# Two batches instead of one in a round of the engines' loops, with the fifteenth batch written out

## The chip, the cores and the metric

The kernel runs on one core of a Trainium2 chip. Its five engines are TensorE (PE in the profile, its weight loads PEld), VectorE (DVE), ScalarE (ACT), GpSimd (POOL) and SyncE (SP, which issues most transfers). Each engine runs a program of its own and waits for the others through semaphores. The metric is the device time of one execution in microseconds (us); the median over three runs stands for the kernel.

## The reference

The input `x` has 16 batches of 512 tokens with 256 features. Each batch is normalised and goes through two branches whose results are added to `x`: an mLSTM block and an RWKV channel mix.

```python
xn = _layernorm(x)
x = x + mlstm(xn) + ffn(xn)
# mlstm: 8 heads of 64, state carried from token to token within a batch
x_t, r_t = up_l(layernorm(xn)), up_r(layernorm(xn))
x_c = silu(causal_conv(x_t))
q, k, v = W_q x_c, W_k x_c / 8, W_v x_t
i, f = soft_cap(W_i x_c), soft_cap(W_f x_c);  o = sigmoid(W_o x_t)
c_t = fe * c_{t-1} + ie * v k^T;  n_t = fe * n_{t-1} + ie * k
h = o * (c_t q) / max(n_t . q, 1)
out = W_down((headnorm(h) + W_skip x_c) * silu(r_t)) + b_down
# ffn: r * (W_v relu(W_k mix_k)^2), r = sigmoid(W_r mix_r), mix = token shift
```

Only tokens of one batch depend on each other; the state is cleared between batches.

## The kernel before, in words

A first block loads the weights, transposes them and splits each into a high and a low part, so that a product in full precision is three TensorE matmuls (lines 749 to 751 and 827 to 829). The main block then has one function per engine. In each of them `body(b, last)` is one batch: two halves `h` of 256 tokens, each of two tiles `c` of 128 tokens. A half has a back part, which turns queries, keys and values into the output of its own tokens (`scores`, `from_state`, `numerators`, `state_update`, then `gt_transposes` and `down`), and a front part, which prepares the next half (`conv`, `ffn_k`, `ffn_r`, `gates`, `heads`, `cols`). The front of a half is put between the back pieces of the half before, by hand, in `half_end`.

The order on each engine is the order in which the code is written. Results go from TensorE to the other engines through a ring of four PSUM banks (`ring`), two banks for scores (`sc_ps`) and two for numerators (`num_ps`); `take` and `filled` wait on a bank's semaphores. The values that a wait compares with are worked out from the batch number by `ring_use`, `sc_use` and `tile_of`; in a loop the batch number is a register of the engine, and in written-out code it is a constant.

TensorE, ScalarE, GpSimd and VectorE each have their own loop of 15 rounds over `body(b, False)`, with no barrier between the engines, and then `body(15, True)`, which makes no front for a next batch in its second half. SyncE has no loop; its 16 batches are written out.

```python
            with nc.Fori(0, B - 1, engines=[pe.engine], hint_back_edge=True) as b:
                body(b, False)
            body(B - 1, True)
```

A batch on TensorE begins with `tokens` for `r` (line 827, weights `wr`) and ends with `cols` (line 818, a transpose of `rows_aw`) and the 12 matmuls of `down` (lines 749 to 751 with `wd`). A batch on VectorE begins with `reset_state` (lines 1432 and 1434) and ends with `result` (line 1531). On ScalarE it begins with `tile_decays` (line 1121) and on GpSimd with `mask` (line 1200).

Of the kernel before, what the change touches and what calls it, by code (L numbers as in the profile page):

```python
# [71 lines left out]
def mlstm_rwkv_block(nc, x, ln_g, ln_b, mh_g, mh_b, W_up_l, b_up_l, W_up_r, b_up_r, W_down, b_down,  # L72
# [9 lines left out]
    B, S, D = x.shape  # L82
# [4 lines left out]
    KD, KP = D // T, P // T  # L87
    HALF = 2 * T
    HALVES = S // HALF
    PAIRS = H // 2  # L90
    HW = HD + 1
    assert HALVES == 2 and D == 256 and P == 512 and HID == 512 and HD == 64 and H == 8

# [4 lines left out]
    with keep:  # L98
        def sb(name, shape, dt=F32, stack=keep):
            return stack.enter_context(nc.sbuf_tensor(name, shape, dt))  # L100
# [9 lines left out]
        def halves(name, shape):  # L110

            return sb(name + "_hi", shape, F32R), sb(name + "_lo", shape, F32R)
# [453 lines left out]
        def flat(a):  # L566
            return a.rearrange("p k t -> p (k t)")

        conv_act = [flat(xc_whole[:, 2 * j:2 * j + 2, :]) for j in range(2)]
        q_t = sb("q_t", [T, PAIRS, HALF])  # L570
        k_t = sb("k_t", [T, PAIRS, HALF])
        q_dec = sb("q_dec", [T, PAIRS, T])
        k_w = sb("k_w", [T, HID])

        th_r = k_w
        dec = [sb(f"dec{c}", [T, 2, PAIRS, T]) for c in range(2)]
        g_all = sb("g_all", [T, PAIRS, HALF])
        rows_dram = nc.dram_tensor("row_scratch", [2, H, HALF], F32, kind="Internal").ap()
# [5 lines left out]
        gt = halves("gt", [T, KP, T])  # L584
        state = sb("state", [T, PAIRS, HW])
        carry = sb("carry", [T, PAIRS])
# [137 lines left out]
        def _(pe):  # L724
# [227 lines left out]
            def body(b, last):  # L952
                kind = "last" if last else "body"
                for h in range(2):
                    n = b * 2 + h
                    front = not (last and h == 1)
                    for c in range(2):
                        if c == 1:
                            tokens(kind, b, h, c, "o", xa_t[h], wo, KD)
                        tokens(kind, b, h, c, "r", xa_t[h], wr, KD)  # L960
                        tokens(kind, b, h, c, "v", xa_t[h], wv, KD)
                        tokens(kind, b, h, c, "skip", xc, ws, KP)
                        if c == 1 and front:
                            transposes_x(kind, b, h + 1, n + 1)
                        scores(b, h, c)
                        from_state(b, h, c)
                        k_tokens(kind, b, h, c)
                        numerators(kind, b, h, c)
                        if not (h == 1 and c == 1):
                            state_update(kind, b, h, c)  # L970
                    half_end(kind, b, h, n)

            first_front()
            pe.wait_ge(buffers_ready, 1)
            with nc.Fori(0, B - 1, engines=[pe.engine], hint_back_edge=True) as b:
                body(b, False)
            body(B - 1, True)

# [2 lines left out]
        def _(act):  # L981
# [108 lines left out]
            def front_heads(kind, b, r, use, j):  # L1090

                dst, bias = (q_t, q_bias) if use == "q" else (k_t, k_bias)
                bank, emptied = filled(kind, b, (f"{use}{j}", r, 0))
                for m in range(2):
                    ins = nc.scalar.activation(dst[:, 2 * j + m, :], bank[:, m * HALF:(m + 1) * HALF],
                                               ACT.Identity, bias=bias[:, 2 * j + m:2 * j + m + 1])
                ins.then_inc(emptied, 1)
# [34 lines left out]
            def body(b, last):  # L1132
                kind = "last" if last else "body"
                for h in range(2):
                    n = b * 2 + h
                    front = not (last and h == 1)
                    for c in range(2):
                        tile_decays(b, h, c, n)
                    for c in range(2):
                        tile_gates(kind, b, h, c)  # L1140
                    if front:
                        front_x(kind, b, h + 1, n + 1, (h + 1) % 2)
                        front_mix_prev(kind, b, h + 1, n + 1)
                        front_mix_high(kind, b, h + 1, n + 1)
                    if front:
                        front_conv(kind, b, h + 1, n + 1)
                    gt_copy(kind, b, h, 0)
                    if front:
                        front_relu(kind, b, h + 1)
                        front_conv_high(n + 1)  # L1150
                        front_ffn(kind, b, h + 1, n + 1)
                        front_rest(kind, b, h + 1, n + 1)
                    gt_copy(kind, b, h, 1)
                    if front:
                        front_heads(kind, b, h + 1, "k", 1)
# [7 lines left out]
            front_ffn("first", 0, 0, 0)  # L1163
            front_rest("first", 0, 0, 0)
            front_heads("first", 0, 0, "k", 1)
            with nc.Fori(0, B - 1, engines=[act.engine], hint_back_edge=True) as b:
                body(b, False)
            body(B - 1, True)

# [2 lines left out]
        def _(pool):  # L1172
# [99 lines left out]
                        front_add(kind, b, h + 1, (h + 1) % 2)  # L1272

            front_first()
            with nc.Fori(0, B - 1, engines=[pool.engine], hint_back_edge=True) as b:
                body(b, False)
            body(B - 1, True)

# [2 lines left out]
        def _(dve):  # L1281
# [261 lines left out]
            def body(b, last):  # L1543
                kind = "last" if last else "body"
                reset_state(b)
                for h in range(2):
                    n = b * 2 + h
                    front = not (last and h == 1)
                    h2 = (h + 1) % 2
                    used = [0]  # L1550
                    link = front_link(n + 1, used)
                    if front:
                        x_stats(dve, n + 1)
                    for c in range(2):
                        if c == 1:
                            add_bias(kind, b, h, 1, "o")
                        add_bias(kind, b, h, c, "r")
                        v_copy(kind, b, h, c)
                        if c == 1 and front:
                            x_normalise(kind, n + 1)  # L1560
                        q_decayed(kind, b, h, c)
                        skip(kind, b, h, c)
                        if c == 0:
                            weigh_scores(b, h, 0)
                            silu_r(b, h, 0)
                            k_weighted(kind, b, h, 0)
                            gate_skip(b, h, 0)
                        else:
                            silu_r(b, h, 1)
                            weigh_scores(b, h, 1)  # L1570
                            k_weighted(kind, b, h, 1)
                            if front:
                                x_low(kind, b, h + 1, n + 1, h2)
                                mix(kind, b, h + 1, n + 1, h2)
                        if c == 0:
                            decay_state(b, h, 0)
                        gate_heads(b, h, c)
                        if c == 1:
                            if front:
                                mix_low(n + 1, 0)  # L1580
                                mix_low(n + 1, 1)
                            if h == 0:
                                decay_state(b, 0, 1)
                            gate_skip(b, h, 1)
                        if c == 0:
                            update_state(b, h, 0)
                        head_stats(b, h, c)
                    if front:
                        conv_silu(n + 1)
                    gt_low(kind, b, h, 0)  # L1590
                    if front:
                        conv_low(n + 1)
                        add_bias(kind, b, h + 1, 0, "o")
                    result(kind, b, h, 0)
                    if h == 0:
                        update_state(b, 0, 1)
                    if front:
                        front_gates(kind, b, h + 1, n + 1, h2, link)
                        front_end(kind, b, h + 1, n + 1, lambda: gt_low(kind, b, h, 1))
                        assert used[0] == FRONT_STEPS, used  # L1600
                    else:
                        gt_low(kind, b, h, 1)
                    result(kind, b, h, 1)
# [19 lines left out]
            add_bias("first", 0, 0, 0, "o")  # L1623
            front_gates("first", 0, 0, 0, 0, link)
            front_end("first", 0, 0, 0, lambda: None)
            with nc.Fori(0, B - 1, engines=[dve.engine], hint_back_edge=True) as b:
                body(b, False)
            body(B - 1, True)

# [27 lines left out]
```

## Time and profile before

| | us |
|---|---|
| median of 3 runs (1629.78 to 1630.64) | 1630.35 |
| profiled execution, its own time | 1629.9 |
| its span in the profile | 1628.1 |
| PE busy | 1598.7 |
| DVE busy | 1222.9 |
| POOL busy | 1020.7 |
| ACT busy | 761.3 |

The span goes from the first to the last recorded instruction, and the execution's own time is 1.8 us more. A busy time is the union of an engine's instructions; register, branch and semaphore instructions are not in it, but the view of one source line lists them, with a small q behind the engine's name, since the engine's sequencer runs them.
### The profile page before, as it was taken

To read this page: it belongs to the slowest core of one execution; us is meant where nothing else is said; L and a number is where in the kernel's file an instruction comes from. 1 tells how busy PE (TensorE), PEld (TensorE's weight loads), DVE (VectorE), ACT (ScalarE), POOL (GpSimd) and SP (SyncE) were. 2 spreads that over 40 slices of the span, in tenths; PEclk is the share of its full clock that TensorE was granted. 3 is DMA by queue.
4 is the path that set the end of the run, shared out by engine and by line. 5 is a ranking of instruction groups with operands and counts; after the bars stand their busy time and mean duration, and the time that the engine had idled before them with its cause. 6 is when DMAs were issued, how large, how long until landed. Compare 5 with 4: busy or idle time off the path is not lost.

```text
span 1628.1 us, 37005 instructions
## 1 busy us (share of the span) xinstructions
PE 1598.7 (98%) x12792; PEld 1461.2 (90%) x12792; DVE 1222.9 (75%) x2833; ACT 761.3 (47%) x1793; POOL 1020.7 (63%) x1506
## 2 busy tenths in 40 slices
PE   7899999999999999999999999999999999999996
PEld 5789999999999999999999999999999999999995
DVE  4577777887777787777787777787777778777774
ACT  3444445444355445445445444544445544444541
POOL 6166656675656676666666665666565667565665
PEclk9999999999999999999999999999999999999997
DMA  7011111011111101112101111101111101111110
GB/s 239 24 38 50 45 52 52 23 39 49 45 52 52 37 25 52 49 45 52 50 13 51 49 45 52 52 20 42 49 45 52 52 30 32 49 46 51 53 35 19
DMA packets 112395, 77.60 MB, mean 48 GB/s; under 512 B 7904, under 2 KB 108640, under 8 KB 112368
## 3 DMA queue, kind: packets, MB, share of 16 engines
q1 hardware_dynamic: 109392, 76.99, 17.2%
q10 hardware_dynamic: 2976, 0.27, 0.1%
q8 instruction: 14, 0.23, 0.1%
q14 instruction: 13, 0.11, 0.0%
HBM read 68.33 MB, written 8.91 MB: 47 GB/s over the span
## 4 chain that ended last, share of the span: by engine, by line
PE 95%; POOL 1%; DVE 0%; issue 0%; ACT 0%; POOLq 0%; DVEq 0%; ACTq 0%
PE ring L749 15%; PE ring L750 14%; PE ring L751 14%; PE ring L827 9%; PE ring L828 9%; PE ring L829 9%; PE num_ps L875 7%; PE sc_ps L843 4%; PE num_ps L865 3%; PE ring L852 2%; PE sc_ps L885 2%; PE ring L896 2%; PE ring L743 2%; PE ring L798 1%; PE ring L796 1%; PE ring L818 0%
## 5 line engine op out<-in xcount | busy, mean ns | idle before, releaser
L1121 ACT ACTIVATE dec<-dec,cols_aw 128x128 f32<-128x128 f32 x512 | 156.7, 391 | 87.8 <-DMA dec<-row_scratch 85.5
L1200 POOL TENSOR_SCALAR_AFFINE_SELECT dec<-dec 128x1024 f32<-128x1024 f32 x64 | 70.8, 1106 | 172.6 <-ACT dec L1121 172.6
L1206 POOL TENSOR_TENSOR sr<-sr,mhg_all 128x512 f32<-128x512 f32 x64 | 86.2, 1346 | 135.2 <-DVE sk L1455 135.2
L749 PE MATMUL ring<-xc_hi,wk_hi 128*128 128x256 f32 x512 | 147.2, 288 | 0.0
L751 PE MATMUL ring<-xc_hi,wq_lo 128*128 128x256 f32 x512 | 144.7, 283 | 0.0
L749 PE MATMUL ring<-xc_hi,wq_hi 128*128 128x256 f32 x512 | 144.7, 283 | 0.0
L750 PE MATMUL ring<-xc_lo,wk_hi 128*128 128x256 f32 x512 | 144.7, 283 | 0.0
L750 PE MATMUL ring<-xc_lo,wq_hi 128*128 128x256 f32 x512 | 144.7, 283 | 0.0
L751 PE MATMUL ring<-xc_hi,wk_lo 128*128 128x256 f32 x512 | 144.5, 282 | 0.0
L1129 ACT ACTIVATE k_w<-sr 128x512 f32<-128x512 f32 x64 | 39.9, 623 | 209.6 <-DVE sr L1440 209.6
L1192 POOL TENSOR_TENSOR base<-base,xa 128x512 f32<-128x512 f32 x32 | 41.6, 1299 | 140.4 <-DVE xa L1420 140.4
L875 PE MATMUL num_ps<-v_sb,dec 128*128 128x65 f32 x1024 | 121.4, 272 | 0.0
L875 PEld LDWEIGHTS num_ps<-v_sb,dec 128*128 128x128 f32 x1024 | 119.4, 192 | 0.0
L1236 POOL TENSOR_TENSOR mh_sc<-mh_sc,minus_half 128x8 f32<-128x8 f32 x64 | 109.8, 1715 | 5.0
L1482 DVE TENSOR_TENSOR dec<-sc_ps,dec 128x512 f32<-128x512 f32 x128 | 82.4, 686 | 30.6 <-PE sc_ps L843 30.6
L829 PE MATMUL ring<-ws_hi,xc_lo 128*128 128x512 f32 x256 | 99.6, 389 | 0.0
L827 PE MATMUL ring<-ws_hi,xc_hi 128*128 128x512 f32 x256 | 99.6, 389 | 0.0
L828 PE MATMUL ring<-ws_lo,xc_hi 128*128 128x512 f32 x256 | 99.6, 389 | 0.0
L750 PEld LDWEIGHTS ring<-xc_lo,wk_hi 128*128 128x128 f32 x512 | 98.0, 191 | 0.0
L751 PEld LDWEIGHTS ring<-xc_hi,wq_lo 128*128 128x128 f32 x512 | 97.9, 191 | 0.0
L749 PEld LDWEIGHTS ring<-xc_hi,wk_hi 128*128 128x128 f32 x512 | 97.9, 191 | 0.0
L749 PEld LDWEIGHTS ring<-xc_hi,wq_hi 128*128 128x128 f32 x512 | 97.9, 191 | 0.0
(246 smaller groups left out, 5591.5 us busy)
## 6 DMA issues: line engine op xcount, KB each, us to landing
dec<-row_scratch SPq DMA_DIRECT2D x128, 256.0 KB, 4.2
g_all<-row_scratch SPq DMA_DIRECT2D x64, 256.0 KB, 4.0
xin<-in_L_attn_x_dram SPq DMA_DIRECT2D x32, 256.0 KB, 2.7
out_dram<-base SPq DMA_DIRECT2D x64, 128.0 KB, 2.0
stage<-in_L_attn_W_q_dram SPq DMA_DIRECT2D x1, 1024.0 KB, 7.3
stage<-in_L_attn_W_k_dram SPq DMA_DIRECT2D x1, 1024.0 KB, 9.9
stage<-in_L_attn_W_v_dram SPq DMA_DIRECT2D x1, 1024.0 KB, 6.6
stage<-in_L_attn_W_o_dram SPq DMA_DIRECT2D x1, 1024.0 KB, 8.9
```

What stands on the lines that cost most here:

```text
L749: pe.matmul(dst, w[0], act[0], start=first, stop=False, skip_group_check=True)
L750: pe.matmul(dst, w[0], act[1], start=False, stop=False, skip_group_check=True)
L751: return pe.matmul(dst, w[1], act[0], start=False, stop=last, skip_group_check=True)
L827: pe.matmul(bank, lhs[0], w[0][:, k, :], start=k == 0, stop=False)
L828: pe.matmul(bank, lhs[0], w[1][:, k, :], start=False, stop=False)
L829: mm = pe.matmul(bank, lhs[1], w[0][:, k, :], start=False, stop=k == nk - 1)
L875: mm = pe.matmul(num_ps[:, i, j * HW:(j + 1) * HW], dec[c][:, i, j, :], v_sb[:, hd * HW:(hd + 1) * HW], start=False, stop=True, skip_group ...
L1121: ins = nc.scalar.activation(dec[c][:, j, i, :], dec[c][:, j, i, :], ACT.Exp, scale=-1.0, bias=cols_aw[:, c, hd:hd + 1])
L1200: nc.gpsimd.affine_select(out=d, in_=d, compare_op=ALU.is_ge, fill=0.0, base=0, pattern=[[0, H], [1, T]], channel_multiplier=-1).then_inc( ...
L1206: nc.gpsimd.tensor_tensor(sr[c][:], sr[c][:], mhg_all[:], ALU.mult).then_inc(gain_ready, 1)
L1236: link(nc.gpsimd.tensor_tensor(rstd, q, minus_half[:], ALU.pow))
L1482: nc.vector.tensor_tensor(dec[c][:, j], sc_ps[:, j, :].rearrange("p (i t) -> p i t", i=PAIRS), dec[c][:, j], ALU.mult).then_inc(sc_emptied ...
```

## The change

The loops of TensorE, ScalarE, GpSimd and VectorE run 7 rounds of two bodies each in place of 15 rounds of one. Batch 14, the fifteenth, is written out behind the loop with constant batch numbers, and batch 15 follows as before. SyncE's program is the same.

```diff
@@ -87,6 +87,7 @@
     HALVES = S // HALF
+    PAIRED = (B - 1) // 2
     PAIRS = H // 2
@@ -972,7 +973,10 @@
             first_front()
             pe.wait_ge(buffers_ready, 1)
-            with nc.Fori(0, B - 1, engines=[pe.engine], hint_back_edge=True) as b:
+            with nc.Fori(0, PAIRED, engines=[pe.engine], hint_back_edge=True) as r:
+                body(r * 2, False)
+                body(r * 2 + 1, False)
+            for b in range(2 * PAIRED, B - 1):
                 body(b, False)
             body(B - 1, True)
...
```

The same four lines stand in place of the loop's head in the functions of ScalarE, GpSimd and VectorE.

TensorE's program where a batch of the loop ends, before: the last matmuls of `down`, the register of the batch number, the branch, and the first matmuls of the batch behind the loop.

```order
L751 MATMUL ring<-wd_hi,gt_lo 128x256
L975 REGISTER_ALU
L975 COMPARE_AND_BRANCH
L827 MATMUL ring<-wr_hi,xa_t_hi 128x512
L828 MATMUL ring<-wr_lo,xa_t_hi 128x512
```

The same place now, between the two bodies of a round (the lines of the code are one further down).

```order
L752 MATMUL ring<-wd_hi,gt_lo 128x256
L729 ISA
L828 MATMUL ring<-wr_hi,xa_t_hi 128x512
L829 MATMUL ring<-wr_lo,xa_t_hi 128x512
L830 MATMUL ring<-wr_hi,xa_t_lo 128x512
```

The branch is gone from this place, and one register instruction (ISA) for a wait's value stands there; the matmuls around it are the same. The branch now stands after the second body, 1160 rows of the listing behind the hint, where it stood 581 rows behind it.

VectorE's program at the same place, before: `result`, the branch, and `reset_state` of the batch behind the loop.

```order
L1428 COPY cols_aw<-ring 128x2x8
L1531 TENSOR_TENSOR base<-ring,base 128x256
L1626 REGISTER_ALU
L1626 COMPARE_AND_BRANCH
L1432 MEMSET state 128x260
L1434 MEMSET state 128x4
```

Now, between the two bodies of a round (lines are ten further down).

```order
L1438 COPY cols_aw<-ring 128x2x8
L1541 TENSOR_TENSOR base<-ring,base 128x256
L1442 MEMSET state 128x260
L1443 REGISTER_ALU
L1444 MEMSET state 128x4
```

VectorE goes from `result` straight to `reset_state` there, without the branch and the hint behind it.

## Rows read from the trace of the kernel before

**Rows 1.** The page: busy time by engine, and the chain by engine.

```profile
PE 1598.7 (98%) x12792; PEld 1461.2 (90%) x12792; DVE 1222.9 (75%) x2833; ACT 761.3 (47%) x1793; POOL 1020.7 (63%) x1506
...
PE 95%; POOL 1%; DVE 0%; issue 0%; ACT 0%; POOLq 0%; DVEq 0%; ACTq 0%
```

**Rows 2.** Busy time by stretch, each from one `cols` (line 818) to the next.

```profile
core 0: us, PE busy (x) PEld busy (x) DVE busy (x) ACT busy (x) POOL busy (x), PEclk, DMA share, GB/s
131.28:179.55 48.27, 48.23 (x387) 44.38 (x386) 36.93 (x85) 23.14 (x55) 31.13 (x46) 1.00 0.16 44
...
276.36:324.89 48.53, 48.53 (x403) 44.87 (x402) 38.23 (x89) 23.21 (x55) 30.98 (x46) 1.00 0.17 44
1486.65:1534.93 48.28, 48.24 (x387) 44.37 (x387) 36.91 (x85) 23.14 (x55) 31.11 (x46) 1.00 0.16 44
1534.93:1583.58 48.65, 48.63 (x403) 44.90 (x402) 38.41 (x89) 23.29 (x55) 30.88 (x46) 1.00 0.15 40
```

**Rows 3.** Line 975, the loop on TensorE's sequencer: ns min/median/max, first and last start.

```profile
L975 PEldq BRANCH_PREFETCH_HINT  x15: 31/31/45, 81.5 to 1438.0; - x15
L975 PEldq FUSED_REGOPS  x15: 50/50/50, 81.6 to 1438.0; - x15
...
L975 PEldq COMPARE_BRANCH  x15: 88/228/257, 179.1 to 1534.5; - x15
```

**Rows 4.** Timeline of PE where the first round ends.

```profile
181.22 0.28 PE L751 MATMUL ring<-wd_hi,gt_lo 128*128 128x256 f32 x1
181.33 0.40 PE L827 MATMUL ring<-wr_hi,xa_t_hi 128*128 128x512 f32 x1
181.57 0.40 PE L828 MATMUL ring<-wr_lo,xa_t_hi 128*128 128x512 f32 x1
```

**Rows 5.** Timeline where the second round ends, two of PE's rows.

```profile
276.36 0.31 PE L818 MATMUL ring<-ident,rows_aw 40*128 40x40 f32 x2
...
278.14 0.40 PE L827 MATMUL ring<-wr_hi,xa_t_hi 128*128 128x512 f32 x1
```

**Rows 6.** Timeline of PE where the loop is left, the same two instructions.

```profile
1534.93 0.31 PE L818 MATMUL ring<-ident,rows_aw 40*128 40x40 f32 x2
...
1536.71 0.40 PE L827 MATMUL ring<-wr_hi,xa_t_hi 128*128 128x512 f32 x1
```

**Rows 7.** DMA queues from 60 to 170 us: packets, MB, share.

```profile
q8 instruction: 7, 0.11, 0.5%
```

**Rows 8.** DMA queues from 170 to 1530 us, all of them.

```profile
q1 hardware_dynamic: 90496, 58.97, 16.1%
q10 hardware_dynamic: 448, 0.23, 0.1%
q14 instruction: 3, 0.02, 0.0%
```

**Rows 9.** DMA queues from 1530 us to the end.

```profile
q8 instruction: 6, 0.10, 0.4%
q14 instruction: 6, 0.05, 0.2%
```

**Rows 10.** Timeline of ACT in the last batch, `tile_decays`.

```profile
1584.42 1.27 ACT L1121 ACTIVATE dec<-dec,cols_aw 128x128 f32<-128x128 f32 x4
1587.96 1.28 ACT L1121 ACTIVATE dec<-dec,cols_aw 128x128 f32<-128x128 f32 x4 [2.27 <-issue]
```

**Rows 11.** Timeline of DVE from the end of the second round.

```profile
278.93 0.28 DVE L1432 MEMSET state<- 128x260 f32 x1 [0.17 <-issue]
...
283.86 0.69 DVE L1451 TENSOR_TENSOR sk<-ring,bs_all 128x512 f32<-128x512 f32 x1 [1.36 <-PE ring L829]
284.94 1.29 DVE L1482 TENSOR_TENSOR dec<-sc_ps,dec 128x512 f32<-128x512 f32 x2 [0.39 <-PE sc_ps L843]
...
287.11 0.69 DVE L1472 TENSOR_TENSOR k_w<-ring,cols_aw 128x512 f32<-128x512 f32 x1
```

**Rows 12.** Timeline of PE and of POOL in the same batch.

```profile
288.00 0.69 PE L885 MATMUL sc_ps<-v_sb,k_w 128*64 128x65 f32 x16
...
279.80 1.11 POOL L1200 TENSOR_SCALAR_AFFINE_SELECT dec<-dec 128x1024 f32<-128x1024 f32 x1 [4.57 <-ACT dec L1121]
```

More of the change, by code:

```diff
@@ L1165, in _ @@
             front_heads("first", 0, 0, "k", 1)
-            with nc.Fori(0, B - 1, engines=[act.engine], hint_back_edge=True) as b:
+            with nc.Fori(0, PAIRED, engines=[act.engine], hint_back_edge=True) as r:
+                body(r * 2, False)
+                body(r * 2 + 1, False)
+            for b in range(2 * PAIRED, B - 1):
                 body(b, False)
@@ L1274, in _ @@
             front_first()
-            with nc.Fori(0, B - 1, engines=[pool.engine], hint_back_edge=True) as b:
+            with nc.Fori(0, PAIRED, engines=[pool.engine], hint_back_edge=True) as r:
+                body(r * 2, False)
+                body(r * 2 + 1, False)
+            for b in range(2 * PAIRED, B - 1):
                 body(b, False)
@@ L1625, in _ @@
             front_end("first", 0, 0, 0, lambda: None)
-            with nc.Fori(0, B - 1, engines=[dve.engine], hint_back_edge=True) as b:
+            with nc.Fori(0, PAIRED, engines=[dve.engine], hint_back_edge=True) as r:
+                body(r * 2, False)
+                body(r * 2 + 1, False)
+            for b in range(2 * PAIRED, B - 1):
                 body(b, False)
```

## The prediction

> **What bounds the kernel now.** I began with the page. PE is busy 98% of the span and the chain that ended last is 95% PE [rows 1], so only what moves PE's instructions moves the time. The second view cuts the run into halves of a batch, from one `cols` to the next [rows 2]. The reader should look at the first column and at PE's busy time beside it: a half that ends within a batch lasts 48.27 us with 48.23 busy, and a half that contains the jump back lasts 48.53 us with 48.53 busy. PE has at most 0.04 us of idle time in either. The difference of 0.26 us is 16 matmuls more (403 against 387), not the jump.
>
> The third view is the branch itself. COMPARE_BRANCH takes 228 ns at the median, and the hint and one register instruction behind it 31 and 50 ns [rows 3], together 0.31 us a round on PE's sequencer. Do the matmuls feel it? In the timeline the last matmul ahead of the first jump starts at 181.22, and the first two behind it at 181.33 and 181.57 [rows 4]: no hole. The sequencer ran the branch at 179.1 [rows 3], 2.2 us before the first matmul behind it started, so the jump lies under matmuls that were already queued.
>
> The last view is the loading of code. From 60 to 170 us, the first pass through the loop, q8 brings 7 blocks of 16 KB [rows 7]. From 170 to 1530 us it brings none [rows 8], and from where the loop is left it brings 6 more [rows 9]. q8 is thus TensorE's queue by its timing: the body of one batch, at most 7 blocks or 0.11 MB, is loaded once and kept for 14 rounds. q14, the other engines' queue, brings 3 blocks in that long stretch, which I put to SyncE, the engine without a loop.
>
> **The change part by part.**
>
> *The matmuls.* The listing shows the same matmuls in the same order; no wait between engines is added. 0.
>
> *Eight jumps fewer.* Before, 14 of 15 rounds jump back; now 6 of 7 do. To price a jump on the path I compare the same two instructions with it and without it. From `cols` to the first matmul of the next batch the second round takes 278.14 - 276.36 = 1.78 us with the jump [rows 5], and leaving the loop takes 1536.71 - 1534.93 = 1.78 us without it [rows 6]. So a jump costs 0.00 and eight fewer give 0. The cover is the 2.2 us by which the sequencer is ahead. If that cover were gone, the 0.31 us would be gained eight times, 2.5 us: that is the bound on the gaining side. VectorE's own jump shows as 0.17 us ahead of the memset [rows 11]; VectorE then idles 1.36 us before the skip product because PE's result isn't there, so 8 x 0.17 = 1.4 us of VectorE's time turn into more waiting, 0 on the path.
>
> *Code that may be loaded again.* Two bodies are at most 14 blocks on TensorE, 0.22 MB. Whether as much is kept, the trace doesn't show; it shows only that 7 are. If it isn't kept, every round loads its blocks again, while it runs. The price of that I take from the first round, which had to load them: the half from 131.28 to 179.55 lasts 48.27 us, and the same half of a later round, with all code there, 48.28 us [rows 2]. Loading straight ahead is free to within 0.01 us a half, at most 0.14 us over the 14 batches of the loop.
>
> *The jump back to a block that isn't there.* This is the open cost: 6 jumps go to the loop's head, and if the head was given up, it must come again. If it is asked for while the last block still runs, it is as free as loading straight ahead. If it is asked for only when the branch wants it, the nearest row is ScalarE's: in the last batch, behind the loop, its second four `dec` activations start with 2.27 us of idle time that waits for nothing but issue [rows 10], where the loop ran all eight as one piece, and q14 loads blocks in this stretch [rows 9]. I read this as a block that came late. Against it stands PE's lead of 2.2 us, so the low bound is 2.27 - 2.2 = 0.1 us a jump. A TensorE block is twice as large, 16 KB against 8 KB [rows 9]; with twice the wait the high bound is 4.54 - 2.2 = 2.3 us. Six jumps then cost 0.6 to 14 us. I take 0, for this reason: when the loop ran for 14 rounds, q8 never loaded the block behind it [rows 8], although loading straight ahead brings blocks before they are needed (the first round didn't wait for them); those behind the loop come from 1530 us on [rows 9]. So the hint at the loop's head steers what is loaded next, to the head and not past the branch, and a steered load is early enough.
>
> The Trainium skill, "Runtime: NRT & Kernel Launch", section Instruction fetch mechanics, speaks against the change: prefetch is purely sequential, an engine keeps two blocks, and a taken branch to a target outside this window forces a fetch before execution can go on. This trace doesn't agree on the window, since 7 blocks stayed through 14 jumps with 0 loads [rows 7, 8]. By the rule the sum would be the first rival's. The same page's Terms give TensorE's instruction memory as up to 128 KiB, which would be 8 blocks; no run here shows that yet, and by it two bodies would not stay.
>
> *The other engines.* VectorE, ScalarE and GpSimd get bodies of twice the size too. If VectorE's head came late by the same 2.27 us, it could use up its idle time of 1.36 and 0.39 us [rows 11] and the 0.20 us between the end of `k_w` (287.11 + 0.69 = 287.80) and the state update that needs it at 288.00 [rows 11, 12]: 1.95 us. PE would lose 0.3 us a jump, 2 us in all. GpSimd has 4.57 us of waiting at its head [rows 12], so nothing there. I take 0, by the same steering.
>
> *Leaving the loop.* It now happens ahead of batch 14 in place of batch 15. The half behind it took 48.65 us where others take 48.53 [rows 2], a cost of 0.12 us that moves and isn't added. ScalarE's late block may now fall on a place with less slack: 0 to 2.3 us, once. I take 0.1.
>
> *Sum.* 1629.9 (the profiled execution's own time) + 0 - 0 + 0 + 0.1 = 1630.0. The median of the runs stands 0.45 us above that execution, so as a median I expect 1630.4 us.
>
> **The rivals.** A difference of 0.2%, 3.3 us, is about what a measurement of this kernel can tell from no change.
>
> *A late head on TensorE, slower.* The place is the branch at the end of a round; the price is 0.1 to 2.3 us a jump, in the middle 1.2, six times 7 us: 1637.5, with 14 us at the upper end, 1644. It decides when the head comes more than 0.55 us too late (6 x 0.55 = 3.3). For it speaks that the trace holds no jump to a block that had been given up, and ScalarE's 2.27 us; against it the missing load past the branch and the lead of 2.2 us. Chance 0.20; of this I give 0.03 to prices that stay within 0.2%. The Trainium skill's rule of the two blocks, named above, is this rival; the trace bears it out in no row so far.
>
> *The jumps did cost, faster.* If each saved jump gave its 0.31 us the time would be 1630.4 - 2.5 = 1628, still within 0.2%; it would take more than 0.41 us a jump to leave it. Against it stand the equal 1.78 us and 48.53 of 48.53 us busy. Chance 0.05, of which 0.03 is over 0.2%.
>
> *Both bodies are kept, no change.* Then the loop loads nothing again; the time is the same 1630.4. Chance 0.10. It differs from the forecast only in the count of code blocks.
>
> *The forecast*: code is loaded again but in time, and one late block may cost up to 2.3 us, 1630 to 1633. Chance 0.65.
>
> **How the numbers follow.** Within 0.2%: 0.65 + 0.10 + 0.03 + 0.02 = 0.80. Slower: 0.17. Faster: 0.03. The likeliest case has the range 1629.5 to 1633 for itself. For 8 in 10 I take 1629 to 1638: the low end leaves out part of the second rival, the high end the upper half of the first.
>
> **What would show it.** Right: a half with the jump lasts 48.53 us, and so does the one with the seam between two bodies; from `cols` to the next batch's first matmul it is 1.78 us at all seams; q8 brings some 13 or 14 blocks a round, around 100 in all, where it brought 14; PE's busy time stays at 1598 to 1600. Wrong: a hole on PE, ended by issue, ahead of the first matmul of the first body in a round, six times, with the halves 0.5 us or more longer there; or VectorE's memset late by over 2 us and the state update behind it waiting. If the hole is on PE, the steering by the hint is the step that failed; if PE waits for VectorE there, it is the 1.95 us of slack. If batch 14 alone is longer, it is the term for leaving the loop.

## The result: slower by 0.6%, and the profile after

The changed kernel takes 1639.1 us (median of 6 runs, 1634.5 to 1647.3) beside 1630.1 us for the kernel before: a ratio of 1.0061, interval 1.0049 to 1.0073. It is slower by 9 us, just outside the range of 1629 to 1638. The profiled execution of the change is the slowest of its six, 1647.3 us with a span of 1645.5. A second trace, taken later, is an ordinary one (1637.4 us, span 1635.7); both are used below. Lines of the code are one further down on PE than before, four on ACT, seven on POOL and ten on DVE.

The page after: busy time, the queue of TensorE's code, and the first row of the chain by engine.

```profile
PE 1602.1 (97%) x12792; PEld 1461.2 (89%) x12792; DVE 1239.0 (75%) x2833; ACT 759.9 (46%) x1793; POOL 1018.1 (62%) x1506
...
q8 instruction: 112, 1.84, 0.5%
...
PE 79%; DVE 7%; DMA 5%; ACT 3%; issue 1%; SPq 1%; POOL 1%; POOLq 0%; DVEq 0%; ACTq 0%
```

Against [rows 1], PE has the same 12792 matmuls, but the chain is 79% PE in place of 95%, and DVE, DMA, ACT and SyncE's sequencer (SPq) have come into it. q8 brings 112 blocks of code. The queues from 170 to 1530 us, where q8 was absent before [rows 8]:

```profile
q8 instruction: 97, 1.59, 0.5%
q14 instruction: 40, 0.33, 0.1%
```

These 1360 us are 6.9 rounds of 197 us, so 97 blocks are 14 a round: with two bodies nothing of TensorE's code stays from one round to the next. Does the jump cost? The loop on PE's sequencer, and the seam at 470 us in the timeline of PE (compare [rows 3, 5]):

```profile
L976 PEldq BRANCH_PREFETCH_HINT  x7: 36/36/45, 80.3 to 1260.3; - x7
...
L976 PEldq COMPARE_BRANCH  x7: 88/432/474, 275.2 to 1454.6; - x7
```

```profile
470.37 0.31 PE L819 MATMUL ring<-ident,rows_aw 40*128 40x40 f32 x2
...
472.15 0.40 PE L828 MATMUL ring<-wr_hi,xa_t_hi 128*128 128x512 f32 x1
```

The branch takes 432 ns in place of 228, but from `cols` to the next batch's first matmul it is 1.78 us, as before, here and at every other seam of the trace. The branch is not where the time went. The stretches show where it did; each goes from one `cols`, called the mark below, to the next.

```profile
core 0: us, PE busy (x) PEld busy (x) DVE busy (x) ACT busy (x) POOL busy (x), PEclk, DMA share, GB/s
524.39:572.67 48.28, 48.24 (x387) 44.39 (x386) 37.05 (x85) 23.11 (x55) 30.95 (x46) 1.00 0.16 45
572.67:621.21 48.54, 48.54 (x403) 44.87 (x403) 38.22 (x89) 23.19 (x55) 31.10 (x46) 1.00 0.16 44
621.21:670.58 49.37, 48.29 (x387) 44.37 (x386) 37.67 (x85) 23.14 (x55) 31.09 (x46) 1.00 0.17 45
670.58:719.47 48.89, 48.60 (x403) 44.87 (x403) 38.64 (x89) 23.26 (x55) 30.89 (x46) 1.00 0.18 45
470.37:524.39 54.02, 50.65 (x403) 46.07 (x402) 42.10 (x89) 23.21 (x55) 31.16 (x46) 0.97 0.15 41
```

The first two rows are as before [rows 2]. The third has 1.09 us more than a half of 48.28, all of it idle time of PE. Over the trace, 14 of the halves are longer by 0.1 to 1.1 us, 6.4 us in all, and two, behind the jumps at 470 and 865 us, by 5.5 and 6.5 us. Seven of the 14 are the second halves of the rounds' second batches (4.7 us), the others stand mostly behind the jumps. What PE waits for, in the table of waits (us in total, times, longest):

```profile
PE sc_ps L886 <- DVE k_w L1482: 8.1, 12, 1.5
PE ring L744 <- DVE xa L1317: 7.7, 3, 3.1
```

Before, the first of these rows is missing, and the second has one wait of 2.6 us, at the start of the program. PE now waits in `state_update` for `k_w`. Back along the chain, ACT in the half from 572.67, which lost nothing, and in the half from 621.21, which lost 1.09 us:

```profile
578.44 2.45 ACT L1125 ACTIVATE dec<-dec,cols_aw 128x128 f32<-128x128 f32 x8 [2.48 <-DMA dec<-row_scratch]
580.79 0.61 ACT L1133 ACTIVATE k_w<-sr 128x512 f32<-128x512 f32 x1
...
628.83 2.45 ACT L1125 ACTIVATE dec<-dec,cols_aw 128x128 f32<-128x128 f32 x8 [4.33 <-DMA dec<-row_scratch]
631.19 0.61 ACT L1133 ACTIVATE k_w<-sr 128x512 f32<-128x512 f32 x1
```

The decays of the second tile start 5.77 us behind the mark in the good half and 7.62 us in the bad one, because the transfer that spreads `row_scratch` into `dec` landed later. The tanh of `r` for the first tile (line 1133, into `th_r`, which shares its buffer with `k_w`) stands behind them in ACT's order, though it needs nothing of them. The bad half goes on, DVE first, then POOL and PE:

```profile
631.83 1.25 DVE L1455 SCALAR_TENSOR_TENSOR sr<-k_w,sr 128x512 f32<-128x512 f32 x1 [0.75 <-ACT k_w L1133]
633.21 0.69 DVE L1482 TENSOR_TENSOR k_w<-ring,cols_aw 128x512 f32<-128x512 f32 x1
```

```profile
631.44 1.10 POOL L1207 TENSOR_SCALAR_AFFINE_SELECT dec<-dec 128x1024 f32<-128x1024 f32 x1 [1.99 <-ACT dec L1125]
```

```profile
633.96 0.69 PE L886 MATMUL sc_ps<-v_sb,k_w 128*64 128x65 f32 x16 [1.04 <-DVE k_w L1482]
```

`silu` (line 1455) waits for the tanh, and then takes 1.25 us where it takes 0.68 in the good half, beside the mask that the late decays have pushed next to it. `k_w` follows and PE stands for 1.04 us. And the transfers, from 622 to 629 us:

```profile
q1 hardware_dynamic: 1744, 1.18, 66.5%
q8 instruction: 1, 0.02, 1.1%
...
dec<-row_scratch SPq DMA_DIRECT2D x2, 256.0 KB, 5.4
```

The same two transfers in the good half, from 573 to 580 us:

```profile
dec<-row_scratch SPq DMA_DIRECT2D x2, 256.0 KB, 4.5
```

In the bad half a block of TensorE's code, at 624.16 us, 2.9 us behind the mark, came while `dec` was being spread, and the landing took 5.4 us against 4.5 in the good half, whose block came 4.9 us behind the mark. By the shares of the view from 622 us the one packet of 16 KB took 0.011 x 16 x 7 = 1.2 us, where one of q1's took 0.665 x 16 x 7 / 1744 = 0.043 us.

Behind the jumps the lateness begins a step earlier, with the issuing. SyncE issues two transfers into `g_all` and then the two into the second tile's `dec`. In an ordinary half of the kernel before, and where it has left its loop:

```profile
421.09 1.25 SPq L700 DMA_DIRECT2D g_all<-row_scratch  x2
422.40 1.15 SPq L693 DMA_DIRECT2D dec<-row_scratch  x2
...
1535.77 2.15 SPq L693 DMA_DIRECT2D dec<-row_scratch  x2
```

And in the changed kernel, in the half from 470.37:

```profile
470.75 1.93 SPq L701 DMA_DIRECT2D g_all<-row_scratch  x2
```

A block of TensorE's code came at 1535.59 and at 471.07 us, 0.7 us behind the mark both times, and the pair of issues then under way took 2.15 us in place of 1.15, and 1.93 in place of 1.25. In the half from 470.37 the first issue also came 1.0 us late (0.38 us behind the mark against 0.62 us ahead of it); `dec`'s last transfer was issued 1.7 us late and then landed in 4.6 us, as in a half that loses nothing. At five of the six jumps of this trace that last issue came 0.4 to 1.4 us later than it ever did in the loop before (2.0 to 3.0 us behind the mark against 1.6 at the most). Why an issue takes longer beside a block isn't shown.

### The profile page after: what moved, and what is told of

Same layout as the page of the kernel before. It is cut to its first block, busy times and chain, and to the rows that moved or that the text cites. A ratio compares the mean times of both kernels' runs of the same rounds, so it can differ in the third digit from the quotient of the medians.

```text
span 1645.5 us, 36719 instructions
## 1 busy us (share of the span) xinstructions
PE 1602.1 (97%) x12792; PEld 1461.2 (89%) x12792; DVE 1239.0 (75%) x2833; ACT 759.9 (46%) x1793; POOL 1018.1 (62%) x1506
## 4 chain that ended last, share of the span: by engine, by line
PE 79%; DVE 7%; DMA 5%; ACT 3%; issue 1%; SPq 1%; POOL 1%; POOLq 0%; DVEq 0%; ACTq 0%
PE ring L750 12%; PE ring L751 11%; PE ring L752 11%; PE ring L828 8%; PE ring L829 8%; PE ring L830 8%; PE num_ps L876 5%; PE sc_ps L844 4%; DMA dec<-row_scratch 3%; PE num_ps L866 3%; PE sc_ps L886 2%; PE ring L853 2%; PE ring L744 2%; DMA row_scratch<-row_i 2%; PE ring L897 1%
## 5 line engine op out<-in xcount | busy, mean ns | idle before, releaser
L1199 POOL TENSOR_TENSOR base<-base,xa 128x512 f32<-128x512 f32 x32 | 41.5, 1297 | 140.1 <-DVE xa L1430 140.1
```

## The experiments

**Theory 1**: a block of TensorE's code that falls beside the spreading of the decays makes them late, and with them the tanh, `silu`, `k_w` and the state update. **Theory 2**: the jump to a head that was given up costs TensorE time. **Theory 3**: the doubled loops of the other engines bring their code late.

### Which engine's loop

The loop of seven rounds on TensorE alone, and on the three others alone:

```diff
-            with nc.Fori(0, B - 1, engines=[pe.engine], hint_back_edge=True) as b:
+            with nc.Fori(0, PAIRED, engines=[pe.engine], hint_back_edge=True) as r:
...
```

> Only TensorE's loop makes two batches a round; VectorE, ScalarE and GpSimd keep 15 rounds of one. Theory 1 (a 16 KB block of TensorE's code, loaded while the decays are spread from `row_scratch` into `dec`, makes the second tile's `dec` late; ScalarE's tanh of `r` is queued behind it, and `silu`, `k_w` and the state update follow): TensorE's code is loaded as in the change, so 1634 to 1640 us, with about 110 blocks on q8 and state updates 0.3 us or more late in the halves where a block falls 0 to 4 us behind the mark. Theory 2 (the jump to a head that had been given up costs TensorE time): the same 1634 to 1640, but the time is lost between `cols` and the first matmul of the next batch, which takes more than 1.78 us. Theory 3 (the loss comes from the doubled loops of VectorE, ScalarE and GpSimd, whose code then comes late): 1630, no half longer than 48.6 us.

Measured 1635.0 us, ratio 1.0029 (1.0017 to 1.0040).

> VectorE, ScalarE and GpSimd make two batches a round; TensorE keeps 15 rounds of one. Theory 1: q8 brings nothing between 170 and 1530 us, and q14's 8 KB blocks are half as long and mostly elsewhere, so 1630 to 1631.5 us. Theory 2: 1630. Theory 3: 1636 to 1640, all of the loss.

Measured 1630.3 us, ratio 1.0001 (0.9992 to 1.0011). The waits of the run with TensorE alone, and the code that the run with the others alone loads from 170 to 1530 us:

```profile
PE sc_ps L886 <- DVE k_w L1476: 4.6, 11, 0.8
```

```profile
q14 instruction: 43, 0.35, 0.1%
```

43 blocks of 8 KB on q14 cost nothing by themselves, and in this run PE never waits for `k_w`. Theory 3 falls. TensorE's loop alone gives 5 us of the 9; the rest comes up again with the long halves.

### The two links

On ScalarE the first tile's tanh pair goes ahead of the second tile's decays, in the changed kernel and in the kernel before:

```diff
                     for c in range(2):
                         tile_decays(b, h, c, n)
-                    for c in range(2):
                         tile_gates(kind, b, h, c)
```

> The changed kernel, but ScalarE makes the tanh pair of the first tile before the decays of the second, so that nothing that the first state update needs is queued behind the second tile's late `dec`. Code loads stay as they are. Theory 1: the late state updates go, 1629.5 to 1631.5 us, though `dec` of the second tile still comes late beside a block. Theories 2 and 3: nothing that they name has changed, 1636 to 1640.

Measured 1632.9 us, 1.0019 (1.0009 to 1.0028), over the 1629.5 to 1631.5 of theory 1 and under the 1636 to 1640 of the others.

> The kernel before with the same order on ScalarE, as the control for the run with the changed kernel. TensorE is busy nearly all of the time there, so all theories expect 1629.5 to 1630.5 us.

Measured 1629.5 us, 0.9999 (0.9990 to 1.0008). The order costs nothing and takes away most of the loss, but not all. One half of the changed kernel with it, DVE and POOL:

```profile
430.34 1.52 DVE L1454 SCALAR_TENSOR_TENSOR sr<-k_w,sr 128x512 f32<-128x512 f32 x1
```

```profile
430.23 1.10 POOL L1206 TENSOR_SCALAR_AFFINE_SELECT dec<-dec 128x1024 f32<-128x1024 f32 x1 [1.59 <-ACT dec L1125]
```

`silu` now starts at its usual place, 9.79 us behind the mark, in every half of the loop from the second on. Here, though, the late mask starts 0.11 us ahead of it and it takes 1.52 us. So theory 1 was short of a link, and the next run cuts that too:

```diff
-                    mask(b, h, 1)
                     gain(b, h, 0)
+                    mask(b, h, 1)
```

> The changed kernel with the tanh pair of the first tile ahead of the second tile's decays (as in the run before, 1632.9 us), and on GpSimd the first tile's gain ahead of the second tile's mask. What that run left is a second link, I think: the late decays push GpSimd's mask onto VectorE's `silu`, which then takes 1.25 to 1.6 us in place of 0.68, and `k_w` is late although the tanh is in time. Theory 1 with both links: with the mask behind `silu` no state update is late, 1629.5 to 1631 us, `silu` at 0.68 to 0.8 us. Rival: `k_w` is late for TensorE's own sake (the transposes of the keys): 1632.5 to 1634, as before.

Measured 1631.3 us, 1.0012 (1.0003 to 1.0022), 0.3 us over what was expected: no wait of PE for `k_w` is left in the table. Its control is the kernel before with both orders.

> The kernel before with both orders of the run with gates and mask moved, as its control. There the halves that contain no seam were 48.37 us in place of 48.28. If that is the price of the order itself, the control has the same 48.37 us and 1630.5 to 1631.5 us, and nothing of the code loads is left in the run with both; if code loads are still paid, the control has 48.28 us and 1629.5 to 1630.3.

Measured 1630.5 us, 1.0006 (0.9998 to 1.0015). The same half in both, of the change first:

```profile
421.04:469.40 48.36, 48.29 (x387) 44.38 (x386) 37.15 (x85) 23.25 (x55) 30.83 (x46) 1.00 0.16 45
```

```profile
422.06:470.43 48.37, 48.30 (x387) 44.38 (x386) 37.05 (x85) 23.25 (x55) 30.55 (x46) 1.00 0.16 44
```

The 48.37 us are the price of the order. With the two links cut, two bodies stand 0.8 us from one body, within what the intervals allow, although q8 brings 98 blocks from 170 to 1530 us, where the change brought 97. Both links are thus shown, and nearly all of the loss goes through them.

### Where the blocks fall

The head of TensorE's loop at other places within a block of code:

```diff
-            with nc.Fori(0, PAIRED, engines=[pe.engine], hint_back_edge=True) as r:
+            with nc.Fori(0, PAIRED, engines=[pe.engine], hint_back_edge=True,
+                         head_slot={pe.engine: 0}) as r:
```

> The changed kernel, but the head of TensorE's loop is put at the first slot of a block of code. By the blocks' times in the trace it stood some 45 instructions into a block, so all later blocks of the round come some 2 to 3 us later: those of the second body that came 2.1 to 3.3 us behind a mark now come at 4.5 to 6, where blocks did no harm. The one at 0.7 us behind the jump stays. Theory 1: the seven halves of the second body that were 0.3 to 1.1 us longer return to 48.28 us, the seams keep their loss: 1633 to 1636 us. Theories 2 and 3: 1637 to 1641, the same halves late.

Measured 1632.4 us, 1.0024 (1.0014 to 1.0035). The half that had 49.25 us at 421 us of the change's trace, and the wait:

```profile
422.24:470.54 48.30, 48.26 (x387) 44.41 (x386) 36.88 (x85) 23.12 (x55) 31.09 (x46) 1.00 0.16 44
```

```profile
PE sc_ps L886 <- DVE k_w L1483: 1.3, 5, 0.4
```

The blocks of the seven second halves came 5.3 to 6.0 us behind the mark in place of 2.1 to 3.3, and these halves lost 0.5 us together in place of 4.7. The time is a little under what was expected, because the halves behind the six jumps lost less than they were to: 1.1 us, where the second trace of the changed kernel (below) has 3.9.

> The changed kernel, but the head of TensorE's loop is put 111 instructions into a block, so the later blocks of the round come some 3 to 5 us earlier than in the change. Theory 1: the blocks at 2.1 to 3.3 us move ahead of the mark, where they do no harm, and those at 5 to 6 us in the first halves of the second bodies move to 1 to 3 us: now these halves are the late ones, and the time stays between 1635 and 1641 us. Theories 2 and 3: the same halves late as in the change.

Measured 1634.6 us, 1.0030 (1.0019 to 1.0042), a little under what was expected, and the place was missed: the first halves of the second batches kept their blocks at 4.9 to 6.5 us and lost 0.1 us at most. The seven second halves, with blocks 2.8 to 3.0 us ahead of the mark, lost 1.0 us, and the seams 3.4. Theory 1 is right that the place decides; where the blocks would go was expected wrongly.

Then no loop at all on TensorE, all 16 batches written out:

```diff
-            with nc.Fori(0, B - 1, engines=[pe.engine], hint_back_edge=True) as b:
+            for b in range(B - 1):
                 body(b, False)
```

> TensorE has no loop, its 16 batches are written out; the other engines keep their 15 rounds of one batch. All of TensorE's code is loaded once, straight ahead, and nothing jumps. Theory 1: some 100 blocks as before, at changing places of the halves; about 3 of 15 us of places do harm, so 5 to 8 of the 28 halves are 0.2 to 1 us late: 1631.5 to 1636 us. Theory 2 (the jump to an absent head): nothing is left to jump to, 1630. Theory 3: 1630.

Measured 1631.2 us, 1.0011 (1.0001 to 1.0020), a little under theory 1's range; the profile decides:

```profile
PE sc_ps L886 <- DVE k_w L1473: 2.4, 6, 0.7
```

Nothing jumps, and still PE waits six times for `k_w`. With the 1.78 us at the seams, theory 2 falls: TensorE loses nothing at the branch, and blocks that come straight ahead are enough to do harm. One of the six waits, of 0.3 us in the half from 1198 us, has no block of TensorE's within 8 us of its mark, so not all of them are explained. The jumps still make the loss larger, by another way than theory 2 has it: behind each of the six a block comes 0.7 to 2.4 us behind the mark, and these halves lose 2.9 us with TensorE's loop alone and 3.9 us in the second trace of the changed kernel. Written out, the same six halves lose nothing.

### What in a block does it

The kernel before, with a transfer of 16 KB that nobody uses in each half:

```diff
...
+                    act.wait_ge(idle_moved, 16 * (n + 1))
+                    act.dma_start(idle_dram[0:16, :], F_k[0:16, :]).then_inc(idle_moved, 16)
                     for c in range(2):
                         tile_decays(b, h, c, n)
...
```

> The kernel before, with one more transfer in each half, 16 KB that nobody uses, from one row of memory to another, issued on ScalarE ahead of the first tile's decays. It is of the size of one block of TensorE's code and runs at about the place where blocks did harm; no code is loaded. If it is the transfers of the decays that a block holds up (theory 1), any 16 KB packet does: `dec` of the second tile comes 0.3 to 1.5 us later in most halves and the time is 1633 to 1650 us. If it is the loading of code as such that holds the engines, nothing happens: 1629 to 1631 us.

> The same 16 KB in the same place, but as 16 rows of 1 KB each. If the harm comes from one large packet that holds one of the 16 DMA engines while the others wait for nothing, small packets spread over the engines cost less than the run with the whole 16 KB: 1629 to 1634 us. If it is the bytes: the same as that run.

Measured 1630.7 us (1.0005, 0.9996 to 1.0015) and 1630.6 us (1.0005, 0.9995 to 1.0014). Both went as packets of 1 KB, so they tell one thing only: the bytes do no harm that can be told from noise. For the third, the transfer is one row of 4093 numbers.

> As the run with the whole 16 KB, which the trace shows to have gone as 16 packets of 1 KB, so that it measured only the bytes: those cost nothing. Here the row has 4093 numbers, which don't divide into 16 equal parts, so that it may go as one packet of some 16 KB, as a block of code does. If it goes as one and the size of a packet is what matters, `dec` of the second tile comes later by 0.3 us or more in most halves: 1633 to 1650 us. If it goes as one and only the loading of code matters: 1629.5 to 1631.5 us. If it is divided again, this tells neither apart and gives the 1630.6 us of the two runs before.

Measured 1633.5 us, 1.0024 (1.0015 to 1.0034). ScalarE's queue over the whole run, first with 16 rows at once (the first of the three), then with one row:

```profile
q10 hardware_dynamic: 4000, 0.80, 0.3%
```

```profile
q10 hardware_dynamic: 3040, 0.80, 0.3%
```

960 packets fewer for the same bytes: 32 a copy there, 2 here. By the medians the one large packet costs some 3 us more than the small ones, without any code in the loop. Its trace, of the slowest of the ten runs, shows less inside the loop: its halves lose 1.2 us together, 0.33 at the most, where a block of code makes up to 1.6. Nearly all the rest of that execution's loss is one half of 54.7 us behind the loop, where a block of code came too. The second tile's decays start 6.44 us behind the mark at the median, against 6.10 in the kernel before. In the seven second halves of the changed kernel, with a block 2.1 to 3.3 us behind the mark, they start at 7.10; the large packet came at 1.7 to 3.8 us. So one large packet makes the decays late where small ones don't, but by about a third of what a block of code does at about the same place. What makes up the rest stays open.

### The second trace and the long halves

> The changed kernel unaltered, for a second trace and more times beside the run with TensorE's loop alone (1635.0 us). In the first trace two halves lasted 54 and 55 us, where the clock fell to 1.2 GHz for 3.4 us behind a long wait of the state update and VectorE then ran beside GpSimd. If such halves are what lies between 1635 and the change's 1639, a trace without them has a span of 1633 to 1637 us and each one adds 5 to 6 us. If not, a trace near 1638 us has no half over 50 us.

Measured 1637.1 us (1633.4 to 1642.3), 1.0048 (1.0032 to 1.0065). The second trace, own time 1637.4, has no half over 50.2 us, as expected for a span under 1637, and its waits for `k_w` make up nearly all of the difference: 1628.1 + 6.8 = 1634.9 against a span of 1635.7.

```profile
PE sc_ps L886 <- DVE k_w L1482: 6.8, 12, 1.5
...
PE ring L744 <- DVE xa L1317: 2.6, 1, 2.6
```

The first trace's extra is two long halves. The one at 470 us in stretches:

```profile
482.00:483.28 1.28, 0.21 (x5) 0.12 (x6) 1.15 (x3) 0.00 (x0) 0.00 (x0) 1.00 0.00 0
483.28:486.69 3.41, 3.41 (x22) 2.81 (x23) 2.85 (x14) 0.00 (x0) 2.16 (x6) 0.50 0.02 5
486.69:495.00 8.31, 6.37 (x30) 4.94 (x30) 6.58 (x9) 1.15 (x2) 7.24 (x12) 1.00 0.00 0
```

PE was idle for 1.07 us, then the granted clock stood at 0.50 (1.2 GHz) for 3.41 us. PE is late now, and so is the normalising of `x` (line 1317): 20.36 us behind the mark, where one half later it came at 17.69. GpSimd's product (line 1249) is late by less, 20.13 us against 18.88, and so the two now run at the same time. DVE, then POOL, each with the same row one half later:

```profile
490.73 1.13 DVE L1317 TENSOR_SCALAR xa<-xin,ln_mv,ln_sc 128x256 f32<-128x256 f32 x1
...
494.31 1.76 DVE L1473 TENSOR_TENSOR q_dec<-q_t,g_all 128x512 f32<-128x512 f32 x1
...
542.08 0.41 DVE L1317 TENSOR_SCALAR xa<-xin,ln_mv,ln_sc 128x256 f32<-128x256 f32 x1
```

```profile
490.50 1.21 POOL L1249 TENSOR_TENSOR hid<-hid,mh_sc 128x512 f32<-128x512 f32 x1
...
543.27 1.44 POOL L1249 TENSOR_TENSOR hid<-hid,mh_sc 128x512 f32<-128x512 f32 x1
```

```profile
494.45 0.65 PE L744 MATMUL ring<-ident,xf 128*128 128x128 f32 x4 [1.94 <-DVE xa L1317]
```

VectorE, beside GpSimd's products, takes 1.13 to 1.76 us for what takes 0.41 and 0.68 otherwise, and PE waits 1.94 us more. To see whether a late tanh, and with it a late state update, does all this alone, the tanh in the kernel before was delayed by small activations whose result nobody uses:

```diff
...
+                if c == 0:
+                    for k in range(4):
+                        nc.scalar.activation(idle[:], sr[c][:, 0:T], ACT.Tanh, scale=0.5).then_inc(idle_step, 1)
+                        act.wait_ge(idle_step, 4 * (b * 2 + h) + (k + 1))
                 nc.scalar.activation(th_r[:], sr[c][:], ACT.Tanh, scale=0.5).then_inc(r_tanh_ready, 1)
```

> The kernel before, with four small activations (128x128, each waiting for the one before) on ScalarE ahead of the first tile's tanh, whose result nobody uses. No code is loaded. They delay the tanh by some 2.0 us, of which about 1.0 us is slack, so the state update is 0.7 to 0.9 us late in every half. If a late state update costs what it is late: 32 halves by 0.8, 1653 to 1659 us, halves of 49.1 and 49.3 us, the clock steady. If every such wait let the clock fall and set VectorE beside GpSimd, as in the two long halves: 5 us a half, 1750 us or more.

> As the run before with five activations: the tanh some 2.5 us later, the state update 1.2 to 1.4 us late, as in the two long halves of the change. If it costs what it is late: 1668 to 1676 us. If a wait of this length lets the clock fall to 1.2 GHz and the rest follows: halves of 53 us and more, 1750 to 1800 us.

> The kernel before with eight of the small activations that delayed the tanh (four gave 1641.8 us, five 1653.1, no clock fall inside the loop in either). By the step from four to five, 0.35 us of lateness each, the state update is 1.7 us late: halves of 50 us, 1630 + 32 x 1.7 = 1684 us, if a wait of this length costs only what it is. The two long halves of the change had waits of 1.1 and 1.5 us: if the clock falls behind waits of this length, some of the halves have 54 us and the time is 1690 to 1780.

> The same with twelve activations: the state update some 3.1 us late, halves of 51.4 us, 1730 us, if the wait alone counts; with falls of the clock, and VectorE then beside GpSimd, halves of 54 to 57 us and 1780 us or more.

Measured 1641.8, 1653.1, 1813.3 and 1917.7 us (1.0081, 1.0161, 1.1144 and 1.1786). The first two cost their waits, which are shorter than reckoned, so both stay under what was expected; the third and fourth run far past the sum of their waits, the third also past the 1780 us that were expected with falls of the clock. The waits with five, the waits with eight, and two halves with eight, of which PE waits 2.13 and 0.99 us for `k_w`:

```profile
PE sc_ps L887 <- DVE k_w L1478: 20.4, 31, 1.4
```

```profile
PE ring L745 <- DVE xa L1313: 53.9, 24, 3.1
PE sc_ps L887 <- DVE k_w L1478: 46.9, 31, 2.3
```

```profile
618.00:673.05 55.05, 50.59 (x403) 45.99 (x402) 41.58 (x89) 25.62 (x63) 31.08 (x46) 0.97 0.14 38
891.56:940.90 49.34, 48.32 (x387) 44.40 (x386) 36.97 (x85) 25.56 (x63) 30.82 (x46) 1.00 0.16 43
```

1628.1 + 20.4 = 1648.5 against a span of 1651.4 with five. With eight, most halves are like the long ones of the change, 54 to 55 us with the clock at 0.97 on the mean, and those in which the clock didn't fall cost their wait alone (48.28 + 0.99 against 49.34). So a late tanh, and the late state update behind it, is enough for a long half, with no code loaded. Which wait makes the clock fall stays open: waits of 1.07 and 1.50 us did in the first trace; 1.50 us in the second and 1.4 us with five activations did not.

## Why the prediction was wrong

**The step that failed** is "Loading straight ahead is free to within 0.01 us a half, at most 0.14 us over the 14 batches". The loading was not free. The step took its price from one pass in which the blocks happened to fall well: those around the mark at 131.28 us came at 122.5 and 140.1, 8.8 us ahead of it and behind it. PE indeed never waited for code. It waited for data whose transfer the code delayed. In the second trace these waits cost 6.8 us; the first, with two long halves, has a span 17.4 us longer than before. The median is 9 us up; how many long halves the runs without a trace had isn't known. (The sum in the step is also off: 0.01 us over the 28 halves of the loop is 0.28 us.) That a block could hurt stood in the rows: the 0.12 us behind the loop's end [rows 2] were put down to leaving the loop, and a block had come there at 1535.6 us, 0.7 us behind the mark, with SyncE's issues 1.0 us longer and the state update 0.09 us late. The row was read as a price of the exit, when it goes with a block's place.

The median lies 1.1 us outside the range, and the same kernel measured again (1637.1 us) lies inside it. That it came so near is luck: the upper part of the range was there for the first rival, a late head, and TensorE lost nothing to its head.

The Trainium skill, "DMA: Bandwidth & Descriptors", section Queues, rings and completion order, says that each DMA engine takes its queues in turn and finishes a whole packet before it goes to the next. The runs agree as far as they go: with 16 KB in one packet the decays start 0.34 us later at the median and the time is some 3 us longer, and in packets of 1 KB the time is not longer by anything that can be told. A block of code makes the decays later by 1.0 us, so this doesn't explain it all.

**The jump** was right: 0 on PE, by the 1.78 us, though the head had been given up. A block comes 2.5 to 2.9 us ahead of the mark at each jump, which would fit a hint that steers the loading to the head, as taken; but one comes 2.6 us ahead of it at the loop's exit too, no row tells which block it is, and no run left the hint out. The first rival, a late head, had the right sign and nearly the right time, 1637.5, for a reason that isn't there. **The count of blocks** was right, 14 a round. **The other engines** were right at 0 by themselves (1.0001); beside TensorE's blocks they add 2 to 4 us (1637.1 and 1639.1 against 1635.0). Of this the second trace has 2.2 us in its waits (6.8 against 4.6); the rest goes with the long halves, and no run took it apart further. **Leaving the loop**: 0.10 us in the half from 1455, the size that was taken, but by luck: it was taken for a late block of ScalarE's, and in this half the state update is 0.10 us late with a block of TensorE's 0.7 us behind the mark. **PE's busy time** is 1602.1, over the 1598 to 1600 given, by the two stretches at 1.2 GHz; in the second trace, which has none, it is 1597.4.

The prediction also stopped a slack too early. It counted 0.20 us between `k_w` and the state update, and looked only for VectorE's code to use it up. ScalarE's tanh behind a transfer, which can use it as well, wasn't looked at.

## What to carry to other kernels

In this kernel a body of 7 blocks stays loaded and costs no transfers; one twice as long is loaded again in each round, and though TensorE never waits for its code, the blocks hold up data. Before a loop is lengthened, look in the trace for the transfers that land just in time, and for what is queued behind them. An instruction that doesn't need a late transfer should not stand behind one that does: the tanh ahead of the decays costs nothing in the kernel before, and with it the changed kernel went from 1639.1 to 1632.9 us.

## What the runs showed of the hardware

A delay of 1 us can come out as 5 to 6. With the state update late by 1.07 us the half lost 5.5 us, through 3.41 us at 1.2 GHz and then through VectorE and GpSimd falling beside one another, where 0.41 us became 1.13 to 1.42. The Trainium skill, "SBUF — State Buffer", section SBUF: two separate sides, says that these two engines share a pair of ports, which the one that starts first holds for its whole instruction while the other stands (of VectorE's instructions, those with two inputs in SBUF are among these, against a GpSimd instruction that reads SBUF). The rows agree: `silu`, with two inputs, takes 1.25 and 1.52 us beside the mask and 0.68 without it, and it ends 0.54 and 0.53 us behind the mask's end, though it started 0.39 and 0.11 us behind the mask's start.

SyncE's issuing also took longer beside a block of code: a pair of issues 2.15 us with one, and 1.15 us without, for a reason that no run shows.
